# Reordered norms behind the last attention batch, and late weight remainders moved from GpSimd to VectorE

## The edit

Behind the loop of heads, the last batch's residual and statistics come ahead of the hidden block and the low part that stood before them. The second and third norm of a batch get their own slots in `stats`, `mv`, `ve`, `rstd` and `coef`. The transposed norm of batch 2 goes to bank 0 and no longer waits for the first hidden block. The fourth block of the shared expert moves behind the logits, half of it ahead of the matmuls that count the tokens and half behind them, and the fifth block ahead of `shared_down(0)`. In the last stage `split_down` leaves GpSimd and becomes `down_low` on VectorE, `choose(0)` moves behind `relu_hidden(0)`, `relu_hidden(2)` and `gelu_low(2)` move ahead, and the parts of `weights_low` move ahead.

```diff
-        coef = sb("coef", [P, 2, TB])
+        coef = sb("coef", [P, 2, 2, TB])
...
-            return 6 if n == 2 * B - 2 else 7
+            return 0 if n == 2 * B - 2 else 7
...
-            for b in range(B):
-                if b == 2:
-                    split_down(0)
-                    split_down(1)
...
+                elif part == "third statistics":
+                    norm_stats(link, [x[:, ds(b * TB + t, 1), :] for t in range(TB)], 1)
...
-                    if batch_at(n, offset) is not None:
+                    if batch_at(n, offset) is not None and (n < STEPS or offset <= H0):
...
             epilogue(B - 1, "heads", link)
+            for part in ("add adjacency", "third statistics"):
+                epilogue(B - 2, part, link)
+            for part in ("residual", "statistics"):
+                epilogue(B - 1, part, link)
             shared_hidden(0)
             low_part(2 * B - 2, B - 2)
-            for part in ("residual", "statistics"):
+            for part in ("add adjacency", "third statistics"):
                 epilogue(B - 1, part, link)
             shared_hidden(1)
-            for part in ("add adjacency", "statistics"):
-                epilogue(B - 1, part, link)
             shared_hidden(2)
-            shared_hidden(3)
             low_part(2 * B - 1, B - 1)
...
             dve.tensor_scalar(tile_expert[:], tilef[:], float(NEXP - 1), None, ALU.min).then_inc(tile_ready, 1)
+            shared_hidden(3)
...
                 if n == 0:
                     weights_low(0)
+                    weights_low(1)
...
                 add_pair(n)
+                if n == 0:
+                    weights_low(2)
                 norm_stats(l45, tiles(x, n), n % 2)
                 if n == 0:
-                    weights_low(1)
+                    weights_low(3)
...
+            def down_low(i):
+                dve.wait_ge(late_high, 5)
+                dve.wait_ge(fa_split, 2 + i)
+                dve.tensor_tensor(fbl[i][:], fb[:, i], fbh[:, i].bitcast(F32), ALU.subtract).then_inc(fa_split, 1)
+
             second_norms(0)
-            for q in (2, 3):
-                weights_low(q)
             second_norms(1)
             dve.wait_ge(late_high, 6)
             heads_low(3, 0)
             heads_low(3, 1)
-            choose(0)
             dve.wait_ge(facol_in, 32)
             second_norms(2)
             low_part(3 * B + 1, 1)
             relu_hidden(0)
+            choose(0)
+            down_low(0)
+            down_low(1)
             second_norms(3)
             relu_hidden(1)
             gelu_low(1)
             low_part(3 * B + 3, 3)
             choose(1)
+            relu_hidden(2)
             choose(2)
             combine(0)
+            gelu_low(2)
             choose(3)
-            relu_hidden(2)
-            gelu_low(2)
...
             spread_out(B - 1)
+            shared_gate(0)
             third_norm(B - 2)
-            shared_gate(0)
             high_part(2 * B - 2, B - 2)
             blend(B - 1)
             shared_gate(1)
             third_norm(B - 1)
             shared_gate(2)
-            shared_gate(3)
+            high_part(2 * B - 1, B - 1)
...
-            high_part(2 * B - 1, B - 1)
...
-            for i in range(FB, FB + BEFORE):
+            for i in range(FB - 1, FB + BEFORE):
                 shared_gate(i)
...
-            pe.wait_ge(sh_ready, 1)
+            pe.wait_ge(max_ready, STEPS)
             transpose_norm(2 * B - 2, B - 2)
             shared_up(1)
             shared_up(2)
-            shared_up(3)
...
-            logits(0)
             pe.wait_ge(wo_ready, B)
             transpose_norm(2 * B - 1, B - 1)
+            pe.wait_ge(xl_ready, 2 * B - 1)
+            logits(0)
             pe.wait_ge(xl_ready, 2 * B)
             logits(1)
...
+            shared_up(3, (0,))
             pe.wait_ge(onehot_ready, 1)
...
+            shared_up(3, (1,))
+            shared_up(4)
             shared_down(0)
-            for i in range(FB, FB + BEFORE):
+            for i in range(FB + 1, FB + BEFORE):
                 shared_up(i)
```

More of the change, by code:

```diff
@@ L359, in norm_bank @@
         def norm_bank(n):
-            return 6 if n == 2 * B - 2 else 7
+            return 0 if n == 2 * B - 2 else 7
         EPILOGUE = ((3, "sums"), (3, "sparse"), (13, "heads"), (16, "residual"), (16, "statistics"), (20, "add adjacency"),
-                    (20, "statistics"))
-        WORK = {"sums": 0.15, "sparse": 0.75, "heads": 0.62, "residual": 0.62, "statistics": 1.2, "add adjacency": 0.7}
+                    (20, "third statistics"))
+        WORK = {"sums": 0.15, "sparse": 0.75, "heads": 0.62, "residual": 0.62, "statistics": 1.2, "add adjacency": 0.7,
+                "third statistics": 1.2}
         BEFORE = 3
@@ L556, in roots_of @@
                     pool.wait_ge(gam_step, 4)
-                    pool.tensor_tensor(coef[:, 1], mv[:, 0, :, 0], gam[:, 0:1].broadcast_to([P, TB]), ALU.mult)
+                    pool.tensor_tensor(coef[:, n, 1], mv[:, n, :, 0], gam[:, 0:1].broadcast_to([P, TB]), ALU.mult)
                 else:
-                    pool.tensor_tensor(coef[:, 1], zero_row[:, 0:TB], mv[:, 0, :, 0], ALU.subtract)
-                step(pool.tensor_tensor(rstd[:, 0], ve[:, 0], mhalf[:], ALU.pow))
+                    pool.tensor_tensor(coef[:, n, 1], zero_row[:, 0:TB], mv[:, n, :, 0], ALU.subtract)
+                step(pool.tensor_tensor(rstd[:, n], ve[:, n], mhalf[:], ALU.pow))
                 if n == 0:
-                    pool.tensor_scalar(coef[:, 0], rstd[:, 0], gam[:, 1:2], 1.0, ALU.mult, ALU.add)
-                pool.tensor_tensor(coef[:, 1], coef[:, 1], rstd[:, 0], ALU.mult).then_inc(rstd_ready, 1)
+                    pool.tensor_scalar(coef[:, 0, 0], rstd[:, 0], gam[:, 1:2], 1.0, ALU.mult, ALU.add)
+                pool.tensor_tensor(coef[:, n, 1], coef[:, n, 1], rstd[:, n], ALU.mult).then_inc(rstd_ready, 1)
             def spread_sums(b):
@@ L691, in _ @@
             split_up(1)
-            def split_down(i):
-                pool.wait_ge(late_high, 5)
-                pool.tensor_tensor(fbl[i][:], fb[:, i], fbh[:, i].bitcast(F32), ALU.subtract).then_inc(fa_split, 1)
             def relu_low(b):
@@ L1205, in blend @@
                 for t in range(TB):
-                    last = act.activation(x[:, b * TB + t, :], x[:, b * TB + t, :], ACT.Identity, scale=coef[:, 0, t:t + 1],
-                                          bias=coef[:, 1, t:t + 1])
+                    last = act.activation(x[:, b * TB + t, :], x[:, b * TB + t, :], ACT.Identity, scale=coef[:, 0, 0, t:t + 1],
+                                          bias=coef[:, 0, 1, t:t + 1])
                 last.then_inc(blended, 1)
@@ L1216, in third_norm @@
                 for t in range(TB):
-                    last = act.activation(xn[:, b * TB + t, :], x[:, b * TB + t, :], ACT.Identity, scale=rstd[:, 0, t:t + 1],
-                                          bias=coef[:, 1, t:t + 1])
+                    last = act.activation(xn[:, b * TB + t, :], x[:, b * TB + t, :], ACT.Identity, scale=rstd[:, 1, t:t + 1],
+                                          bias=coef[:, 1, 1, t:t + 1])
                 last.then_inc(xn_ready, TB)
```

## What the kernel has to compute

```python
x = x + attn0(layernorm(x))                        # 16 heads, causal, ALiBi
x = x + xattn0(ctx, layernorm(x))                  # blend: (1-g)*layernorm(x) + g*top-k adjacency
x = x + ffn0(layernorm(x))                         # 8 experts, top 1, plus a shared expert
x = x + attn1(layernorm(x))                        # 16 heads of 128, decay, gate, rms norm
x = x + xattn1(ctx, layernorm(x))                  # 0.6*sigmoid(si+sj) + 0.4*layernorm(x)
x = x + ffn1(layernorm(x))                         # two experts, gelu and relu, one chosen per token
# ffn0
logits = x @ router_w.T;  top_vals, top_idx = top_k(logits, 1)
shared = silu(x @ shared_gate_w) * (x @ shared_up_w) @ shared_down_w
# ffn1
h0 = gelu(x @ W0a.T + b0a); out0 = h0 @ W0b.T + b0b
h1 = relu(x @ W1a.T + b1a); out1 = h1 @ W1b.T + b1b
return out0 * mask0 + out1 * (1 - mask0)
```

## Baseline

| | |
|---|---|
| time, median of 3 runs | 695.06 us (694.34 to 695.42) |
| time of the profiled execution | 691.73 us |
| its span | 689.6 us |
| busy in the span | PE 93%, DVE 46%, ACT 42%, POOL 36% |
| 155 to 200 us: busy, granted clock | PE 34.52 us, DVE 16.20 us; clock 0.92 |
| 605 to 628 us | PE 17.95 us, DVE 21.00 us; clock 1.00 |
| 628 to 642 us | PE 13.95 us, DVE 10.35 us; clock 0.88 |
| 642 to 688 us | PE 41.61 us, DVE 41.74 us; clock 0.96 |
| TensorE's wait for head_parts (L1022), once | 2.9 us |
| TensorE's waits for wol (L1101), two | 2.2 us |

### Its profile

How to read it: one execution, slowest core, us unless ns; L and a number is a source line. 1 busy time by engine, 2 the same in 40 slices (tenths; PEclk the granted TensorE clock), 3 DMA queues, 4 the chain that set the end, 5 groups by cost and what they waited for, 6 DMA issues and landing times.

```text
span 689.6 us, 10893 instructions
## 1 busy us (share of the span) xinstructions
PE 644.7 (93%) x3818; PEld 531.1 (77%) x3818; DVE 317.6 (46%) x964; ACT 287.0 (42%) x630; POOL 248.2 (36%) x263
## 2 busy tenths in 40 slices
PE   8878889897789999999999999999999999988987
PEld 5866667675555666788888888989898887888987
DVE  5989988864321111182212121212111121488897
ACT  6468878864212222174233333333333323521431
POOL 7138765521400000055484444444434312422220
PEclk9999999999899999999999999999999999999999
DMA  8350000003940111124201101010100005000001
GB/s 279 121 176 2 2 1 2 1 1 122 375 174 27 43 46 43 42 62 184 62 17 44 38 23 38 23 38 23 38 23 0 1 0 169 0 1 1 1 16 47
DMA packets 25049, 39.80 MB, mean 58 GB/s; under 512 B 3184, under 2 KB 17712, under 8 KB 24880
## 3 DMA queue, kind: packets, MB, share of 16 engines
q1 hardware_dynamic: 24240, 37.17, 16.2%
q0 software_dynamic: 768, 2.10, 0.9%
HBM read 33.23 MB, written 6.03 MB: 57 GB/s over the span
## 4 chain that ended last, share of the span: by engine, by line
PE 71%; DVE 14%; ACT 6%; issue 4%; POOL 2%; DMA 2%; SPq 0%; DVEq 0%; POOLq 0%; ACTq 0%
PE banks L1432 11%; PE banks L1434 11%; PE banks L1433 11%; PE banks L1659 8%; PE banks L1780 4%; PE banks L1769 4%; PE banks L1675 4%; PE banks L1869 2%; PE banks L1781 2%; PE banks L1770 2%; PE banks L1530 2%; DMA sd<-in_sd 2%; DVE work L757 2%; ACT pr L1239 1%; DVE top L754 1%
## 5 line engine op out<-in xcount | busy, mean ns | idle before, releaser
L989 DVE TENSOR_TENSOR masked<-banks,decay 128x512 f32<-128x512 f32 x32 | 22.1, 692 | 144.1 <-PE banks L1770 144.1
L653 POOL TENSOR_TENSOR square_sum<-square_sum,squares 128x512 f32<-128x512 f32 x32 | 41.1, 1284 | 127.6 <-ACT squares L1347 127.6
L1432 PE MATMUL banks<-xh,wh 128*128 128x512 f32 (+1 forms) x200 | 80.3, 401 | 0.2 <-DVE xl L741 0.2
L1434 PE MATMUL banks<-xh,wl 128*128 128x512 f32 (+1 forms) x200 | 77.2, 386 | 0.0
L1433 PE MATMUL banks<-xl,wh 128*128 128x512 f32 (+1 forms) x200 | 77.1, 386 | 0.0
L1659 PE MATMUL banks<-gu,xgT 128*128 x120 | 54.2, 595 | 1.8 <-ACT xgT L1276 1.8
L583 POOL TENSOR_TENSOR qm<-qT,headmask 128x256 f32<-128x256 f32 x64 | 38.5, 616 | 36.2 <-PE banks L1523 34.4
L998 DVE SCALAR_TENSOR_TENSOR heads<-gd,banks 128x512 f32 (+1 forms) x32 | 22.0, 688 | 62.7 <-PE banks L1781 62.7
L1347 ACT ACTIVATE squares<-banks 128x512 f32<-128x512 f32 x32 | 19.1, 598 | 64.5 <-DVE heads L998 64.5
L1530 PE MATMUL banks<-ident,pr 128*128 128x128 f32 x192 | 33.0, 282 | 12.3 <-ACT prT L1246 11.6
L1434 PEld LDWEIGHTS banks<-xh,wl 128*128 128x128 f32 x200 | 37.6, 188 | 8.5
(11 more groups left out here) (285 smaller groups left out, 1800.7 us busy)
## 6 DMA issues: line engine op xcount, KB each, us to landing
gu<-in_gu SPq DMA_DIRECT2D x8, 1024.0 KB, 8.5
head_raw<-in_heads SPq DMA_DIRECT2D x16, 384.0 KB, 3.0
dn<-in_dn SPq DMA_DIRECT2D x8, 512.0 KB, 10.3
v_raw<-in_vpairs SPq DMA_DIRECT2D x8, 256.0 KB, 2.6
wo<-in_wo SPq DMA_DIRECT2D x1, 2048.0 KB, 8.0
sorted_in<-zero_row SPq DMA_DIRECT2D x15, 128.0 KB, 4.0
xg<-sorted_in SPq DMA_DIRECT2D x15, 128.0 KB, 2.1
sorted_out<-yb SPq DMA_DIRECT2D x15, 128.0 KB, 1.7
```

Of the source, the lines that this page charges most:

```text
L653: pool.tensor_tensor(square_sum[:, half], square_sum[:, half], squares[:, half], ALU.add)\
L989: dve.tensor_tensor(masked[:, p, :, 0:S], banks[:, 4:6, 0:S], decay[:, ds(h, 1), :].broadcast_to([P, TB, S]), ALU.mult)
L1432: pe.matmul(dst, lh, rh, start=first, stop=False)
L1434: return pe.matmul(dst, ll, rh, start=False, stop=last)
```

## On the chip

The kernel now needs 1.6% less time.

With the change the kernel takes 682.48 us (median, 682.04 to 683.28), against 694.70 us (694.05 to 695.42) for the kernel before beside it: 12.2 us less, ratio 0.984 with a 95% interval of 0.9815 to 0.9864. The profiled executions took 682.04 and 691.73 us, 9.7 us apart: the profiled one of before is 3 us shorter than its own timed median, so the traces show less of the gain than the times do.

A forecast was written before the change was run, and what follows sets the result against it. The prediction took TensorE, 93% busy, as the bound, with only its waits to be won. From 695.06 us it took 6.5 us behind the heads and 4.5 us at the end: 684.0 us, range 680.5 to 688.5 us.

The forecast's parts named there:

- the steps for the last stage: Last stage: without GpSimd's pair VectorE's chain loses some 4.1 us, fbl costs VectorE 2.4 us; 4.5 us won at the end.
- the step that says how the stretch behind the heads wins its time: Behind the heads: earlier residual and moved shared blocks filling TensorE's waits win about 6.5 us until the routed tiles start.
- the two parts add up: Whole kernel: 6.5 us from behind the heads and 4.5 us from the last stage are both subtracted from 695.06 us.
- TensorE alone sets the pace from the routed tiles on: From the routed tiles on: TensorE alone sets the pace and passes on the about 6.5 us won before them.
- the filled waits: Behind the heads: shared blocks moved behind the logits fill TensorE's onehot wait (1.65 us) and separate the counts from sd.
- The strongest way to the other side: Routed tiles held by scatter and weight loads, fbl's 2.4 us on full VectorE at the end: 697 us; slower, chance 0.03.

## Looking back

### Why the prediction was right

The forecast was 684.0 us with a range of 680.5 to 688.5; the kernel takes 682.48 us, from 694.70 us. Direction and range were right, and the steps for the last stage held in the main; the step that says how the stretch behind the heads wins its time failed, and that its size came out is in part luck.

**The main cause** is that two serial chains across the engines each lost a delay on VectorE. Behind the heads, the last batch's residual no longer stands behind a low part: it comes at 154.31 us instead of 159.23, its adjacency at 158.89 instead of 164.88 (6.0 us earlier, forecast as 5 to 6), and the slots, the places that the tokens are scattered to, at 173.45 instead of 179.82. With the residual alone put back the kernel took 687.28 us, 4.65 us more than the 682.63 us of a kernel on the same chip with the residual first and the expert's blocks in their old places. In the traces, the stretch from the last adjacency on VectorE to the second routed tile took 54.46 us before, 50.01 us with the change and 55.63 us with the residual alone put back. In the last stage, GpSimd's two subtractions no longer stretch VectorE's normalise: with them alone put back that stage took 90.22 us instead of 86.87, 3.35 of the 4.7 us that it had won.

**That the two parts add up held, as far as the scatter of the times lets one see.** With the part behind the heads alone the kernel took 686.80 us and with the part of the last stage alone 690.18 us, beside 693.82 us for the kernel before: 7.0 and 3.6 us, together 10.6, where the ratio of both together gives 11.1 us (1.6% of 693.82).

**The last stage was forecast at 4.5 us and its trace shows 4.7** (91.60 to 86.87 us). The forecast let TensorE be 6 us early where the last projection of heads ends and VectorE 3.6, with part of TensorE's lead lost again to a full VectorE. Counted from the scaling of the sums of squares that opens this stage, TensorE turns the last norm but one 39.97 us in (630.77 - 590.80), before 46.23 (641.57 - 595.34): 6.3 us early. VectorE starts the last batch's residual sum 42.46 us in (633.26 - 590.80), before 46.43 (641.77 - 595.34): 4.0 us early. TensorE then waits 3.4 us in three places for low parts that VectorE makes. The moved subtractions cost VectorE 2.56 us, forecast as 2.4. TensorE's wait of 2.9 us for the heads' low parts is gone, its waits for the low parts of the output weights fell from 2.2 to 0.2 us, and the clock, which was granted at 0.88 for the 14 us behind the first of them, is 1.00 from 580 to 678 us.

The mechanism behind it was read from two rows that start and end together: two subtractions on GpSimd, 4.78 us, and two normalise instructions on VectorE, 4.87 us, which take 0.74 us when GpSimd is quiet. The Trainium skill, page "SBUF — State Buffer", section "Who interferes with whom", says that where a VectorE instruction uses the port pair that it shares with GpSimd, as a tensor_scalar can, whichever issues first holds the pair for the whole instruction and the other blocks. The trace agrees: each normalise took 2.47 us beside a subtraction of 2.41 us and ended right behind it (0.41 us when GpSimd is quiet), while the subtractions on GpSimd were hardly slowed (others of their size take 2.34 to 2.40 us).

**The step that failed is that TensorE alone sets the pace from the routed tiles on**: the forecast had the moved blocks of the shared expert fill the waits for the onehot and sd, win about 6.5 us until the routed tiles start, and TensorE pass that on. The blocks did fill the waits, and with the sd product at the full clock (7.15 us for 9.81) TensorE was through with the shared expert's part 9.9 us earlier, at 188.1 us instead of 198.0. But the scattered rows came only 6.4 us earlier (their first load is issued at 189.3 us instead of 195.7), so that the first tile began 7.4 us earlier, at 191.98 us. TensorE idled 3.86 us for the rows, the clock was then granted at 0.66 between 190 and 200 us, which is its half level of 1.2 GHz for most of the first tile, and the tile's eight gate and up matmuls took 6.26 us instead of 3.70. That ate 2.6 us, and 4.6 us of lead were left at the second tile. With the blocks in their old places the sd product ran at the lower clock instead (10.14 us for 7.15), the first tile at the full one (3.70 us), and the kernel took 682.63 us: the move of the blocks is worth nothing that shows. With 30 spare matmuls in the wait the first tile, now 3.2 us later, took 3.70 us again, but the kernel took 686.54 us, and why it loses behind the routed tiles stays open. The Trainium skill, page "TensorE: Matmul & The Clock Gate", section "What's actually happening", describes a gate that halves the clock by how busy TensorE has been; these runs agree as far as the long waits go, though the old order met a slow first tile (5.39 us) behind a wait of only 1.41 us in one execution and a full-speed one (3.70 us) in another.

**The stretch behind the heads came out at about the forecast size of 6.5 us nevertheless**: 7.0 us in the times of the part alone, 4.5 us between the two traces. This is in part luck, as the filled waits that were to bring it won nothing that shows, and putting back the residual took all of it away. What the norms' own slots and the new bank add by themselves was not measured. The profiled execution of before had no slow first tile and took 691.73 us where its timed median is 694.70. Among 13 further executions of before, the four that took 690.6 to 691.1 us had a mean granted clock of 0.989 to 0.990 and the six of 693.0 to 694.3 us one of 0.983 to 0.986; four thousandths of 690 us are an estimated 2.8 us, the size of the difference. That a slow first tile is where the others lose it is the likely reading, but such a tile was seen in one trace of the old order only.

**The strongest way to the other side came by half.** It had the routed tiles held by a scatter and loads that win nothing, and the moved subtractions landing on a full VectorE, for 697 us. The tiles were indeed held by the scattered rows, but scatter and loads moved forward by 6.4 us with the slots, because both hang on the same residual, and the 2.56 us on VectorE were less than the 4.1 us that it no longer waited.

### What to carry to other kernels

Where a stage ends in a serial chain across engines, order each engine's queue by that chain first and let the filling work follow: here the place of one residual on VectorE was worth 4.65 us, while moving 2.8 us blocks of TensorE's work into the gaps of the same stretch was worth nothing that shows, since TensorE then idled elsewhere and paid for it at the lower clock. When an elementwise row on VectorE is several times its usual length, look for a GpSimd row with the same start; giving the work to VectorE can be cheaper than letting it run beside it. Compare several executions before a difference of 2 to 3 us behind an idle stretch of TensorE is put down to a change.

### What was not expected of the hardware

A stretch at the lower clock moved rather than went, in the one trace that there is of each kernel. It fell on the sd product before (9.81 us) and with the blocks put back (10.14 us), on the first routed tile in the kernel after (6.26 us), and with that tile at full clock by spare matmuls, a clock of 0.86 showed up between 294 and 306 us, where the kernel after has 1.00. With only the last stage changed it fell on both the sd product and the first tile (0.76 from 176 to 190 us, 0.79 from 199 to 207 us). A float32 matmul of 128 by 128 counts as two rows in these traces, a transpose of that shape as one: 30 spare matmuls are 60 rows and 6.86 us, 0.23 us for each.
